# Causal mask of the softmax's first pass: from VectorE's reduction to a TensorE product, with short row tiles of several heads in one PSUM bank

## What was changed

The units of the first pass become 38 a group: row tiles with 128 keys in their last chunk put all four heads into one bank, those with 256 keys put two heads into one, and the others stay as they are. The number of score products stays at 48 a group. In the 22 units that hold a diagonal block, TensorE adds the mask by one more bf16 product (stationary `mask_t`, moving `ident_b` repeated for each head; 128, 256 or 512 columns). VectorE takes the maxima with a plain reduction along the free axis, one per bank, and writes nothing back. The full mask in SBUF goes. The weights by which units are shared among the steps, and the units after which VectorE does its other work, are set anew.

```diff
 def max_units():
-    return [(i, kc, j, min(CH, (i + 1) * P - kc * CH))
-            for i in reversed(range(NT)) for kc in range(i * P // CH + 1) for j in range(GH)]
+    out = []
+    for i in reversed(range(NT)):
+        for kc in range(i * P // CH + 1):
+            w = min(CH, (i + 1) * P - kc * CH)
+            heads = {1: 4, 2: 2}.get(w // P, 1)
+            out += [(i, kc, j, heads, w, kc == i * P // CH) for j in range(0, GH, heads)]
+    return out
...
-    unit_time = [w + 48 for _, _, _, w in UNITS]
+    unit_time = [heads * w + 128 for _, _, _, heads, w, _ in UNITS]
...
-            pool.memset(mask[:, :], 0.0).then_inc(s["cst_v"], 1)
...
-            pool.affine_select(out=mask[:, :], in_=mask[:, :], compare_op=ALU.is_ge, fill=-BIG, base=S - P,
-                               pattern=[[-1, S]], channel_multiplier=1).then_inc(s["cst_v"], 1)
...
                 def unit_max(g, u):
-                    i, kc, j, w = UNITS[u]
+                    i, kc, j, heads, w, _ = UNITS[u]
                     n = g * DPG + u
                     need(dve, "dq", n + 1)
-                    x0 = kc * CH - i * P + S - P
-                    dve.tensor_tensor_reduce(unit_bank[n % 3][:, 0:w], unit_bank[n % 3][:, 0:w], mask[:, x0:x0 + w], 1.0, -3e38, ALU.add,
-                                             ALU.max, mx[:, j, i, kc:kc + 1]).then_inc(s["df"], 1)
+                    dve.tensor_reduce(mx[:, j:j + heads, i, kc], unit_bank[n % 3][:, 0:heads * w].rearrange("p (h w) -> p h w", h=heads),
+                                      AX_X, ALU.max).then_inc(s["df"], 1)
...
-                                if u in (2, 4, 6, 8):
-                                    sum_step(g - 1, 1, u // 2 - 1)
-                                if u == 14:
+                                if u in (1, 3, 5, 7):
+                                    sum_step(g - 1, 1, u // 2)
+                                if u == 10:
                                     out_high(g - 1, 1)
-                            if u - mid in (0, 2, 4, 6):
-                                sum_step(g, 0, (u - mid) // 2)
-                            if u - mid == 12:
+                            if u - mid in (0, 2, 3, 5):
+                                sum_step(g, 0, (0, 2, 3, 5).index(u - mid))
+                            if u - mid == 8:
                                 out_high(g, 0)
...
                 def unit(g, u):
-                    i, kc, j, w = UNITS[u]
+                    i, kc, j, heads, w, diagonal = UNITS[u]
...
-                    pe.matmul(unit_bank[n % 3][:, 0:w], q_stk[g % 3][0:STK, j, i * P:i * P + P],
-                              k_stk[g % 3][0:STK, j, kc * CH:kc * CH + w], start=True, stop=True).then_inc(s["dq"], 1)
+                    bank = unit_bank[n % 3][:, 0:heads * w].rearrange("p (h w) -> p h w", h=heads)
+                    for h in range(heads):
+                        last = pe.matmul(bank[:, h, :], q_stk[g % 3][0:STK, j + h, i * P:i * P + P],
+                                         k_stk[g % 3][0:STK, j + h, kc * CH:kc * CH + w], start=h == 0, stop=True,
+                                         skip_group_check=True)
+                    if diagonal:
+                        last = pe.matmul(bank[:, :, w - P:w], mask_t[:, :], ident_b[:, :].unsqueeze(1).to_broadcast([P, heads, P]),
+                                         start=False, stop=True, skip_group_check=True)
+                    last.then_inc(s["dq"], 1)
```

More of the change, by code:

```diff
@@ L301, in build @@
         x_rows = at("x_rows", STK0 + 64 * KiB, [P, NT, D])
-        mask = at("mask", 160 * KiB, [P, S])
         x_in = at("x_in", 164 * KiB, [P, 2, D])
@@ L678, in _ @@
             pool.memset(onev[1][:, :], 1.0).then_inc(s["zr"], 1)
-            pool.wait_ge(s["cst_v"], 7)
+            pool.wait_ge(s["cst_v"], 6)
             pool.affine_select(out=ident[:, :], in_=ident[:, :], compare_op=ALU.not_equal, fill=1.0, base=0,
@@ L1106, in _ @@
                 row_norm(s["xn_1st"], i)
-            dve.wait_ge(s["cst_v"], 14)
+            dve.wait_ge(s["cst_v"], 12)
             dve.wait_ge(s["cst"], 80)
@@ L1423, in _ @@
                 last.then_inc(s["modm"], 1)
-            pe.wait_ge(s["cst_v"], 14)
+            pe.wait_ge(s["cst_v"], 12)
             pe.wait_ge(s["modc"], 6)
```

## The computation

```python
scores = jnp.einsum('bqhd,bkhd->bhqk', Q, K)
causal = jnp.tril(jnp.ones((S, S), bool))
scores = jnp.where(causal[None, None], scores, -jnp.inf)
attn = jax.nn.softmax(scores.astype(jnp.float32), axis=-1).astype(X.dtype)
out = jnp.einsum('bhqk,bkhd->bqhd', attn, V).reshape(B, S, D)
return out @ Wo.T + bo
```

## The kernel as it stood

| | us |
|---|---|
| median of 3 runs | 2136.38 |
| lowest, highest run | 2132.69, 2136.63 |
| span of the profiled execution | 2135.2 |
| TensorE (PE) busy | 1743.3 (82%) |
| PE weight loads (PEld) busy | 1055.7 (49%) |
| VectorE (DVE) busy | 1357.5 (64%) |
| ScalarE (ACT) busy | 753.2 (35%) |
| GpSimd (POOL) busy | 483.0 (23%) |

### Profiler output for the unedited kernel

How to read it: one execution, slowest core, us unless ns; L and a number is a source line. 1 busy time by engine, 2 the same in 40 slices (tenths; PEclk the granted TensorE clock), 3 DMA queues, 4 the chain that set the end, 5 groups by cost and what they waited for, 6 DMA issues and landing times. The chain is left out here.

```text
span 2135.2 us, 28747 instructions
## 1 busy us (share of the span) xinstructions
PE 1743.3 (82%) x9301; PEld 1055.7 (49%) x9301; DVE 1357.5 (64%) x3430; ACT 753.2 (35%) x1440; POOL 483.0 (23%) x476
## 2 busy tenths in 40 slices
PE   4399998879999987999998789998806777777875
PEld 0275444667544566744456674445604444444443
DVE  3556877755687875668787566878684444454443
ACT  2314554231455323145531314552103333343332
POOL 2000102410001331000133000013303444444443
PEclk9699999899999998999999999999957878798777
DMA  8684213148322214833321573421135777787774
GB/s 353 261 220 128 61 71 110 65 169 213 105 61 108 87 49 184 213 90 81 112 78 45 195 202 81 121 75 75 59 102 144 200 194 194 199 215 209 202 188 94
DMA packets 105408, 299.57 MB, mean 140 GB/s; under 512 B 23591, under 2 KB 24243, under 8 KB 99223
## 3 DMA queue, kind: packets, MB, share of 16 engines
q1 hardware_dynamic: 94012, 271.17, 40.4%
q0 software_dynamic: 11264, 26.75, 7.0%
HBM read 221.85 MB, written 75.47 MB: 139 GB/s over the span
## 5 line engine op out<-in xcount | busy, mean ns | idle before, releaser
L1141 DVE CUSTOM_DVE_ANT_0 pD<-pD,mask 128x512 f32<-128x512 f32 (+3 forms) x512 | 284.5, 577 | 86.6 <-PE pD L1479 83.5
L847 ACT ACTIVATE p_buf<-pA 128x512 f32<-128x512 f32 (+3 forms) x512 | 242.4, 498 | 225.9 <-PE pA L1499 137.9
L722 POOL TENSOR_TENSOR od<-od,tmp 128x512 f32<-128x512 f32 x32 | 41.1, 1283 | 902.0 <-DVE tmp L1172 902.0
L1495 PE MATMUL pA<-q_stk,k_stk 97*128 97x512 f32 (+3 forms) x512 | 199.1, 413 | 1.6 <-ACT p_buf L847 1.6
L1479 PE MATMUL pD<-k_stk,q_stk 97*128 97x512 f32 (+3 forms) x512 | 189.3, 389 | 2.8 <-DVE mx L1141 2.3
L1433 PE MATMUL pA<-wgs,gt 128*96 128x384 f32 x768 | 173.2, 382 | 9.7 <-DVE gt L1377 9.7
L1141 DVE CUSTOM_DVE_ANT_0 pB<-pB,mask 128x512 f32<-128x512 f32 (+3 forms) x256 | 149.3, 583 | 47.9 <-PE pB L1479 46.0
L777 POOL DMA_INDIRECT out<-ye,ids x64 | 117.9, 1842 | 245.7 <-DVE ye L1370 200.8
L1513 PE MATMUL pC<-p_buf,v_rows 128*32 128x512 f32 (+3 forms) x1536 | 166.6, 506 | 2.0 <-ACT od L475 2.0
L1513 PE MATMUL pC<-p_buf,ones 128*32 128x512 f32 (+3 forms) x1536 | 164.8, 501 | 0.0
L847 ACT ACTIVATE p_buf<-pB 128x512 f32<-128x512 f32 (+3 forms) x256 | 124.2, 485 | 100.7 <-PE pB L1499 96.9
(11 more groups left out here) (229 smaller groups left out, 3367.8 us busy)
## 6 DMA issues: line engine op xcount, KB each, us to landing
weg<-in_w_gu SPq DMA_DIRECT2D x64, 768.0 KB, 6.1
q_stk<-scr_qk SPq DMA_DIRECT2D x48, 512.0 KB
k_stk<-scr_qk SPq DMA_DIRECT2D x48, 512.0 KB
wed<-in_w_dn SPq DMA_DIRECT2D x64, 384.0 KB, 4.4
scr_qk<-hi_s SPq DMA_DIRECT2D x64, 256.0 KB, 2.1
scr_qk<-lo_s SPq DMA_DIRECT2D x64, 256.0 KB, 2.3
x_rows<-in_x SPq DMA_DIRECT2D x10, 1024.0 KB, 8.1
wq<-scr_w SPq DMA_DIRECT2D x10, 1024.0 KB, 6.4
```

The source lines that it names most:

```text
L847: act.activation(p_buf[:, st % 2, j, q0:CH], score_bank[v % 3][:, q0:CH], ACT.Exp).then_inc(s["ex"], 1)
L1141: dve.tensor_tensor_reduce(unit_bank[n % 3][:, 0:w], unit_bank[n % 3][:, 0:w], mask[:, x0:x0 + w], 1.0, -3e38, ALU.add, ALU.max, mx[:, j, ...
L1495: last = pe.matmul(score_bank[v % 3][:, q0:CH], k_stk[g % 3][0:STK, j, kt * P:kt * P + P], q_stk[g % 3][0:STK, j, c * CH + q0:(c + 1) * CH ...
```

## Expected

The prediction took TensorE to bound the kernel where the change acts, with VectorE close behind. It summed +40 us for mask products and -30 us for recovered bank waits to about 10 us slower, 2146 us, range 2100 to 2180.

## Measured

Change in run time: +1.5%.

| | before | after |
|---|---|---|
| median, us | 2136.51 (2132.69 to 2140.44) | 2170.05 (2164.04 to 2173.24) |
| ratio to before, 95% interval | | 1.0152 [1.0129, 1.0175] |
| span of the profiled execution, us | 2135.2 | 2170.7 |

What follows compares the result with a forecast made beforehand.

Steps and rivals of the forecast that it cites:

- TensorE bounds the second pass: Second pass of a batch: TensorE busy 147.76 of 149 us, VectorE 119.43, ScalarE 80.88, so TensorE sets the time.
- The price of a mask product: In TensorE's fixed order: about 0.12 us for 128 columns, more for wider ones; 352 products cost 50 us, about 40 net.
- the 25 to 35 us of waits to be recovered: TensorE's waits for a bank, about 70 us on three banks, partly hidden behind matmuls; 25 to 35 us recoverable.
- 150 us freed: VectorE over 16 groups: plain reductions and ten fewer instructions per group free some 150 us, nearly all off the path.
- The forecast's strongest way to the other side: VectorE paces the steps holding units; bank waits go, masks fill idle slots: about 2100 us. Chance of faster overall 0.39.
- the forecast's 10 us of mask products absorbed in them: On TensorE, some of the mask products' 50 us falls into gaps waiting for exponentials, leaving about 40.

## Looking back

### Why the prediction had the direction right and the size wrong

The forecast was about 10 us slower (2146 us, range 2100 to 2180), as +40 us for the mask products less 30 us of TensorE's waits for a bank. The time came out 33.5 us slower, at 2170.05 us: inside the range, with the loss more than three times what was named. That the direction was right is in part luck: it had been given a chance of 0.48, and the price that outweighed the relief was itself set some 10 us too high.

In what follows a unit is a piece of the attention's first pass: score products into one of three PSUM banks, of which VectorE then takes the row maxima. A score is one product of queries by keys, of either pass; in the second pass the exponentials are then multiplied by the values and by ones, in eight matmuls each. A group is four heads of a batch, and its length is measured from the end of group 1 to the end of group 2 of the first batch, counted from 0.

**The main cause.** The 352 mask products lie in the fixed order of the engine that has no time to spare, and nothing of their price came back. Without the products, the rest of the change took 2139.39 us, ratio 1.0006 [0.9988, 1.0025] to the kernel before (2136.38 us). With the products alone put into the kernel before, it took 2165.56 us, ratio 1.0148 [1.0113, 1.0183]; the whole change is 1.0152 [1.0129, 1.0175]. Making the products twice added another 27.5 us. In the twelve groups with units beside them it comes to 12 x 2.52 = 30 us of the 30.7 that the products cost the changed kernel (a group takes 47.08 us with them and 44.56 without). Put alone into the kernel before, they take 12 x 1.83 = 22 us there, of 29; the rest lies outside these groups and was not taken apart.

**That TensorE bounds the second pass** was right. It is busy for 46.77 of 47.08 us of a group after the change, as it was for 44.68 of 44.84 before. Windows of the same group of the changed kernel (length, PE, PEld, DVE, ACT, POOL, granted clock and so on):

```profile
283.15:330.23 47.08, 46.77 (x344) 22.46 (x344) 33.27 (x62) 23.28 (x50) 5.10 (x4) 1.00 0.21 79
```

**The price of a mask product** (0.12 us at 128 columns, 50 us in all, 40 after some is absorbed in gaps) was of the right size but too high. The products alone cost 29 us; a group of the changed kernel takes 47.08 us with its 22 products and 44.56 without, so 0.115 us each; with 128 columns each, in the kernel before, a group takes 46.67 us against 44.84, so 0.083 us each. The second set cost 0.075 us each. The price was also taken to grow with the columns, and mostly it does not: with 16 columns a head in place of 128 a group takes 46.33 us, so 1.77 of 2.52 us stay.

Where a product stands between two scores, the next 512-wide score takes 0.32 us to the start of its successor instead of 0.23, whether the product has 16 columns or 128. Ahead of the products by the values or by ones the columns do show: the next start comes 0.11 us after a product of 16 columns and 0.16 us after one of 128.

The loads point to the reason for the fixed part: the weights of a score are normally loaded during the 512-wide matmul ahead, while behind a mask product the load of 0.20 us starts with the product, which starts the next matmul 0.04 us later. From the start of that load to the start of the matmul behind the score it is 0.35 us in the changed kernel (264.63 to 264.98). Where a 512-wide score has no mask product ahead of it and its load still starts only with it, behind the products by ones, it is nearly as much, 0.34 us (251.38 to 251.72 with VectorE's maxima cut to a quarter of the columns). A second product at the same place, which makes no further load late, adds 0.05 us. The mask's own load is short, 99 ns against 196 for a score's.

Of these loads the Trainium skill, page "TensorE: Matmul & The Clock Gate", section "Weight-path perf modes", says that 128 columns of weights that are not FP32 load in a faster way, measured at about twice the speed; the trace agrees, with 99 against 196 ns.

**The step that failed is the 25 to 35 us of waits to be recovered.** It failed twice over.

First, VectorE was hardly relieved. The forecast added 708 ns for the masked maximum and 141 ns for reading the accumulator, and set 650 to 700 ns for a plain one against the sum: 150 us freed. Busy time fell by 46 us. The two records of the masked form overlap with their neighbours. The timeline of VectorE in the kernel before:

```profile
251.43 0.73 DVE L1141 CUSTOM_DVE_ANT_0 pD<-pD,mask 128x512 f32<-128x512 f32 x1
252.08 0.14 DVE L1141 DVE_READ_ACCUMULATOR2_ANT mx<- 128x1 f32 x1
252.08 0.73 DVE L1141 CUSTOM_DVE_ANT_0 pB<-pB,mask 128x512 f32<-128x512 f32 x1
252.73 0.14 DVE L1141 DVE_READ_ACCUMULATOR2_ANT mx<- 128x1 f32 x1
```

The accumulator read starts together with the next maximum, at 252.08, and the pair takes 0.65 us from start to start. The changed kernel's timeline of VectorE:

```profile
253.43 0.69 DVE L1140 TENSOR_REDUCE mx<-pD 128x1 f32<-128x512 f32 x1 [0.32 <-PE pD L1480]
254.04 0.68 DVE L1140 TENSOR_REDUCE mx<-pB 128x1 f32<-128x512 f32 x1
254.64 1.28 DVE L1140 TENSOR_REDUCE mx<-pD 128x1 f32<-128x512 f32 x2
```

The plain form takes 0.60 us. Both forms go through a bank's 512 columns at nearly the same pace. The Trainium skill, page "VectorE: DVE Perf Modes", section "The perf-mode tier table", lists `tensor_reduce` at 1x only, and `tensor_tensor` with an operand in PSUM at 1x too. The trace fits this, with 0.60 against 0.65 us, though the masked maximum is not that very operation.

Second, the waits that were counted are mostly no waits for VectorE. The profile names VectorE for 47.6 us of idle time ahead of the units' weight loads on two of the three banks, and after the change for 47.4; on the third bank it fell from 28.7 to 16.3. In group 2 there are seven to nine such pauses, and five of them last exactly 0.84 us in every kernel looked at: before, after, with the plain maximum alone and with maxima over a quarter of the columns. Before the change these five are 4.20 of 5.23 us. They follow the eight matmuls by ones, which last 1 us; the load begins about as those end. One such pause in the kernel before, in the timelines of VectorE, TensorE and its loads:

```profile
296.25 0.14 DVE L1141 DVE_READ_ACCUMULATOR2_ANT mx<- 128x1 f32 x1
296.27 1.06 PE L1513 MATMUL pC<-p_buf,ones 128*32 128x512 f32 x8
297.26 0.19 PEld L1479 LDWEIGHTS pD<-k_stk,q_stk 97*128 97x128 f32 x1 [0.84 <-DVE mx L1141]
```

The unit that loads at 297.26 needs the bank whose maximum was read out by 296.39, 0.87 us earlier; at all five pauses the bank had been free for 0.5 us or more. With the maxima cut to a quarter of the columns VectorE was done with all banks 0.60 us before such a load. The profile names the semaphore's owner, but what the load followed was TensorE's own work. So there was little to recover: with VectorE relieved of 247 us, far more than the change could give, 10.9 us came back, ratio 0.9938 [0.9909, 0.9967], and over the whole span TensorE's idle time ahead of units was still put down to VectorE for 69.1 us (82.8 before, 69.1 with the change). The plain maximum alone gave nothing that can be measured, 0.9993 [0.9968, 1.0018].

**The forecast's strongest way to the other side**, VectorE setting the pace in the steps that hold units, was to give about 2100 us. The run with maxima over a quarter of the columns speaks against it: 2125.86 us with 247 us less work for VectorE. The work taken from VectorE had been all but free, and on TensorE it had its full price.

**The shared banks and the new order** gave no time of their own that can be told: a group takes 44.56 us with them and without mask products, and 44.64 us with 48 separate units and a plain maximum.

What stays open: the waits for exponentials, which also end idle times of TensorE's loads, were not tried, so that the forecast's 10 us of mask products absorbed in them is not shown; that the late load is the fixed part of the price is read from the traces and was not tested by a run of its own, so that the change of number format between the two kinds of product stays a rival; and which of the short pauses gave the 10.9 us was not followed up.

### What to carry to other kernels

Before work is moved from one engine to another, ask what a group of the receiving engine's work costs with nothing else changed; here a product that adds a mask of 128 columns cost 0.08 us on the average and 0.12 us between two scores, where by the traces it is too short to hide the next weight load. Before an idle time is counted as recoverable, look at when its named releaser had really finished, and whether pauses of one fixed length follow the engine's own work. Cost an instruction from start to start of its neighbours, not by adding the lengths of overlapping records.

### What the runs showed of the hardware

- Eight times the columns make a mask product less than half as dear again: 0.080 us each with 16 to 64 columns, 0.115 us with 128 to 512 (group lengths of 46.33 and 47.08 us against 44.56 without, over 22 products). Between two scores 16 and 128 columns cost the same, 0.04 us to the next start and then 0.32; ahead of products by ones the next start comes after 0.11 and 0.16 us.
- In group 2 the load of a unit's weights behind the eight matmuls by ones starts about as they end, five times after 0.84 us without a load, in four kernels whose VectorE is busy for 1110 to 1358 us.
- Where maxima follow each other without a pause, the accumulator read of a masked one (141 ns in its record) starts together with the next, so that the pair costs 0.65 us for 512 columns where its records add up to 0.85.
